# A graph network's tile sums taken from one merged list of tile-chunk pairs, with each layer as one stage

### Which function is being tuned?

```python
# first network: one step with batch norm
msg = node_feats[src] + edge_feats
agg_mean = segment_sum(msg, dst, N) / maximum(deg, 1.0)[:, None]
h = (1.0 + eps[0]) * node_feats + agg_mean
h = relu(_batchnorm(h @ W1 + b1, gamma1, beta1))
h = relu(_batchnorm(h @ W2 + b2, gamma2, beta2))
...
# second network: three layers, all outputs kept
for l in range(3):
    out1 = _seg_mean((h @ lin1_w[l].T)[src], dst, n)
    out2 = _seg_mean((h @ lin2_w[l].T)[dst], src, n)
    h = relu(h @ root_w[l].T + root_b[l] + out1 + out2)
    xs.append(h)
return concatenate(xs, axis=-1) @ final_w.T + final_b
```

### Which lines change?

A tile is now every 400th node (node n lies in lane n div 400 of tile n mod 400), so there are 400 tiles in 50 groups of eight. All pairs of a tile and a chunk that can share an edge are put in one list of 400 + 196 - 1 = 595, in order of both; pair p is one one-hot product, added into the tile's place in a ring of four PSUM banks. The places, the chunks and the counts to wait for are read by TensorE into registers, ten for every four pairs. ScalarE takes a finished group from the ring, times 1/degree, and clears the bank. The carried sums, their scan and their spill to DRAM are gone. A layer is one stage of two passes over the list: in the first the root product of a group follows 25 steps of eight pairs later, in the second the turning and the next layer's product. The transposed rows of a layer are stored for the next layer's root product instead of being turned again. In the first network the gather adds into the edge attributes in the DMA, the pairs are summed in that stage, and `mix_nodes` loads the finished means.

```diff
N = 50000
 E = 25000
 C = 196
+B = 4
+CG = C // B
+Q = 125
+T = N // Q
 J = 8
 H = J // 2
-G = 49
-T = G * J
-B = C // G
-NP = T * P
-LAST = (N - (G - 1) * P * J) // J
+G = T // J
+NP = P * T
 PAD = NP - 1
+PAIRS = T + C - 1
+BATCHES = (PAIRS + 3) // 4
+HOTS = (PAIRS + 7) // 8
+LAG = (C + J - 1) // 8
...
+    w = table.shape[1] * J
+    v = table.rearrange("(p t) d -> p (t d)", t=T)
+    return v[:, g * w:(g + 1) * w] if isinstance(g, int) else v[:, bass.ds(g * w, w)]
...
+class Pairs:
...
+    def clear(self, t):
+        t.wait_ge(self.zeroed, 1)
+        for n in range(BANKS):
+            self.nc.tensor.matmul(self.ring[:, n * 512:(n + 1) * 512], self.k.ident[:, :], self.zeros[:, :], start=True, stop=True).then_inc(self.free, 1)
+    def match(self, dve, d, n):
+        at = d * HOTS + n
+        if at >= 3:
+            before = (at - 3) // HOTS, (at - 3) % HOTS
+            dve.wait_ge(self.done, before[0] * BATCHES + min(2 * before[1] + 2, BATCHES))
+        self.nc.vector.tensor_tensor(self.oh[:, at % 3], self.k.lanes[:, :].unsqueeze(1).to_broadcast([P, 8, P]),
+                                     self.k.match[:, d, 8 * n:8 * n + 8].unsqueeze(2).to_broadcast([P, 8, P]), ALU.is_equal).then_inc(self.hot, 1)
+    def add(self, t, d, n, msg, starts=None):
+        at = d * HOTS + n
+        for b in (2 * n, 2 * n + 1):
+            if b >= BATCHES:
+                continue
+            why = "worked out from ranks, clamped to the tables"
+            _, places = self.nc.values_load_multi_w_load_instructions(self.k.pair[0:1, d, b, 4:8], engines=[t.engine], min_val=0, max_val=(8 * BANKS - 1) * D, skip_runtime_bounds_check_because=why)
+            _, chunks = self.nc.values_load_multi_w_load_instructions(self.k.pair[0:1, d, b, 0:4] if starts is None else starts[0:1, b, :], engines=[t.engine], min_val=0, max_val=msg.shape[1] - msg.shape[1] // C, skip_runtime_bounds_check_because=why)
+            _, waits = self.nc.values_load_multi_w_load_instructions(self.k.pair[0:1, d, b, 8:10], engines=[t.engine], min_val=1, max_val=2 * max(CG, G))
+            t.wait_ge(self.arrived, waits[0])
+            t.wait_ge(self.free, waits[1])
+            t.wait_ge(self.hot, at + 1)
+            for q in range(4):
+                if 4 * b + q < PAIRS:
+                    last = self.nc.tensor.matmul(self.ring[:, bass.ds(places[q], D)], self.oh[:, at % 3, 4 * (b % 2) + q, :], msg[:, bass.ds(chunks[q], D)], start=False, stop=True, skip_group_check=True)
+            last.then_inc(self.done, 1)
+    def empty(self, act, d, g, to, emptied):
+        _, full = self.nc.values_load_multi_w_load_instructions(self.k.full[0:1, d, g:g + 1], engines=[act.engine], min_val=1, max_val=2 * BATCHES)
+        act.wait_ge(self.done, full[0])
+        bank = (d * G + g) % BANKS * 512
+        for j in range(J):
+            last = self.nc.scalar.activation(to[:, j * D:(j + 1) * D], self.ring[:, bank + j * D:bank + (j + 1) * D], ACT.Copy, scale=self.k.inv[:, d, g * J + j:g * J + j + 1])
+        last.then_inc(emptied, 1)
+        act.wait_ge(emptied, d * G + g + 1)
+        self.nc.scalar.copy(self.ring[:, bank:bank + 512], self.zeros[:, :]).then_inc(self.free, 1)
+class Gather:
+    def __init__(self, nc, s, arrived):
+        self.nc, self.arrived = nc, arrived
...
+    def fetch(self, pool, n, to, table, index, add=False):
...
+            self.nc.gpsimd.indirect_dma_start(out=to(q), out_offset=None, in_=table, in_offset=bass.IndirectOffsetOnAxis(ap=index(q), axis=0),
+                                              **({"compute_op": ALU.add} if add else {})).then_inc(self.landed[n % 4], 16)
+    def count(self, pool, n):
+        wait_apart(pool, self.landed[n % 4], (n // 4 + 1) * 16 * B, self.arrived)
+def first_edges(nc, k, so, table, own, mean_tab):
...
+        pr = Pairs(nc, k, s)
+        ga = Gather(nc, s, pr.arrived)
...
+        ranks_at = [n * HOTS // CG for n in range(CG)]
...
+                for n in range(CG):
+                    if n >= 4:
+                        pool.wait_ge(ga.landed[n % 4], n // 4 * 16 * B)
+                    ga.fetch(pool, n, lambda q: own[:, B * n + q, 0:D], table, lambda q: so.other[:, B * n + q:B * n + q + 1], add=True)
+                    if n >= 1:
+                        ga.count(pool, n - 1)
+                ga.count(pool, CG - 1)
...
+                pr.clear(t)
...
+                for n in range(HOTS):
+                    for r in range(CG):
+                        if ranks_at[r] == n:
+                            rk.prefix(t, r, r % 4)
+                    pr.add(t, 0, n, rows_of, so.first_rows)
+            @block.vector
+            def _(dve):
+                pr.zero(dve)
+                rk.second_start(dve)
+                for n in range(HOTS):
+                    for r in range(CG):
+                        if ranks_at[r] == n:
+                            rk.one_hot(dve, r, r % 4)
+                    pr.match(dve, 0, n)
+                    for r in range(CG):
+                        if ranks_at[r] == n - 1:
+                            rk.read(dve, r, r % 4)
+                for r in range(CG):
+                    if ranks_at[r] == HOTS - 1:
+                        rk.read(dve, r, r % 4)
+                rk.spots(dve)
...
+                act.wait_ge(pr.zeroed, 1)
+                for g in range(G):
+                    if g >= 4:
+                        act.wait_ge(stored[g % 4], g // 4 * 16)
+                    pr.empty(act, 0, g, mean[:, g % 4, :], emptied)
+                    act.dma_start(rows(mean_tab, g), mean[:, g % 4, :]).then_inc(stored[g % 4], 16)
...
+MEANS = 29
+AHEAD = 6
...
+def layer_steps(nc, k, layer, m_tab, t_tab, next_m, next_t, z_tab, y_tab, out):
...
+            def _(pool):
+                for n in range(2 * CG):
+                    d, c = n // CG, n % CG * B
+                    if n >= 4:
+                        pool.wait_ge(ga.landed[n % 4], n // 4 * 16 * B)
+                    if d == 1:
+                        pool.wait_ge(pr.done, min((c + B - 1 + T - 1) // 4 + 1, BATCHES))
+                    ga.fetch(pool, n, lambda q: msg[:, (c + q) * D:(c + q + 1) * D], table, lambda q: k.other[:, d, c + q:c + q + 1])
+                    if n >= 1:
...
+                def root(g):
+                    t.wait_ge(t_loaded[g % AHEAD], (g // AHEAD + 1) * 16)
+                    if g >= 2:
+                        t.wait_ge(y_added, 2 * g - 2)
+                        t.wait_ge(z_part, 2 * g - 2)
+                    for q in range(H):
+                        at = nc.tensor.matmul(two[g % 2][:, q * 4 * D:(q + 1) * 4 * D], turned_in[:, g % AHEAD, q * P:(q + 1) * P], k.root(layer), start=True, stop=True)
+                    at.then_inc(rooted, 1)
+                def turn(g):
+                    t.wait_ge(summed, g + 1)
+                    if g >= 2:
...
+                    for q in range(H):
+                        at = nc.tensor.transpose(ps_t[:, g % 2 * 512 + q * P:g % 2 * 512 + (q + 1) * P], mean[:, z_of(g), 2 * q * D:2 * (q + 1) * D], k.ident[:, :])
+                    at.then_inc(turned, 1)
+                def product(g):
+                    t.wait_ge(kept, g + 1)
+                    if g == 0:
+                        t.wait_ge(y_added, 2 * G)
+                        t.wait_ge(z_part, 2 * G)
...
+                    for q in range(H):
+                        if g >= 1 and q % 2 == 0:
+                            t.wait_ge(m_kept, 2 * g - 1 + q // 2)
+                        at = nc.tensor.matmul(ps_w[:, q * 4 * D:(q + 1) * 4 * D], rows_t[:, g % 3, q * P:(q + 1) * P], k.lin(layer + 1), start=True, stop=True)
+                        if q % 2 == 1:
+                            at.then_inc(made, 1)
+                pr.clear(t)
+                for n in range(HOTS):
+                    pr.add(t, 0, n, msg)
+                    if n >= LAG:
+                        root(n - LAG)
+                for n in range(HOTS + 3):
+                    if n < HOTS:
+                        pr.add(t, 1, n, msg)
+                    if LAG + 3 <= n:
+                        product(n - LAG - 3)
+                    if LAG <= n < HOTS:
+                        turn(n - LAG)
...
+                def add_root(g):
+                    dve.wait_ge(rooted, g + 1)
+                    dve.wait_ge(emptied, g + 1)
+                    dve.wait_ge(y_loaded[g % AHEAD], (g // AHEAD + 1) * 16)
+                    v = two[g % 2][:, :].rearrange("p (j w) -> p j w", j=J)
+                    zt, yt = tiles(mean[:, g % MEANS, :]), tiles(y[:, g % AHEAD, :])
+                    for h in range(2):
+                        j = slice(h * H, (h + 1) * H)
+                        nc.vector.tensor_tensor(yt[:, j, :], v[:, j, 0:D], yt[:, j, :], ALU.add).then_inc(y_added, 1)
+                        nc.vector.tensor_tensor(zt[:, j, :], v[:, j, D:2 * D], zt[:, j, :], ALU.add).then_inc(z_part, 1)
+                    dve.wait_ge(z_part, 2 * g + 2)
```

(180 more changed lines are left out.)

816 lines of the change are left out of this document (236 added, 580 removed).

### Where does the old version spend its time?

The page is one execution under the profiler, slowest core; times in us unless marked ns, Lnnn a source line. Parts: engine busy times, 40 slices in busy tenths (PEclk is TensorE's granted clock), DMA queues, the critical chain, the costliest instruction groups (busy, mean ns, idle before and its releaser), DMA issues. The chain is left out here.

```text
span 4170.3 us, 73083 instructions
## 1 busy us (share of the span) xinstructions
PE 3016.9 (72%) x15507; PEld 2345.0 (56%) x15508; DVE 2965.3 (71%) x6960; ACT 1262.8 (30%) x4366; POOL 1829.7 (44%) x1968
## 2 busy tenths in 40 slices
PE   6641334877989777576894987759949877598588
PEld 2110002445743355465794986659849766598577
DVE  9963985889966786345986864468968544787786
ACT  0000210113434466111331771113328511132253
POOL 1002774761100377577772007777600277776000
PEclk9875555558999888687665998966669988566686
DMA  0002432112335699575453667745537677345354
GB/s 18 19 19 58 143 122 82 26 23 84 111 101 138 183 327 294 157 235 179 140 160 131 239 250 231 233 131 158 160 144 262 242 226 237 90 147 151 115 166 140
DMA packets 339490, 633.15 MB, mean 152 GB/s; under 512 B 67013, under 2 KB 86147, under 8 KB 338867
## 3 DMA queue, kind: packets, MB, share of 16 engines
q1 hardware_dynamic: 264899, 541.08, 38.9%
q0 software_dynamic: 56448, 52.30, 6.7%
q10 hardware_dynamic: 18032, 38.54, 2.5%
HBM read 309.80 MB, written 321.88 MB: 151 GB/s over the span
## 5 line engine op out<-in xcount | busy, mean ns | idle before, releaser
L750 POOL DMA_INDIRECT msgs_of<-m_tab,kept_other x1176 | 1189.5, 1011 | 979.1 <-POOLq L84 622.5
L1176 DVE TENSOR_TENSOR edges_z<-edges_ps_w,kept_root_b 128x256 f32<-128x256 f32 x294 | 124.9, 425 | 441.8 <-PE edges_ps_w L1164 431.4
L325 POOL DMA_INDIRECT sorted<-attr_attr,early_spot x196 | 193.1, 985 | 430.6 <-POOLq L84 371.2
L1164 PE MATMUL edges_ps_w<-kept_wt,edges_pairs_sb 128*128 128x256 f32 x1176 | 355.7, 455 | 2.0 <-ACT edges_pairs_sb L1076 2.0
L325 POOL DMA_INDIRECT sorted<-early_pay,early_spot x196 | 205.3, 1048 | 289.3 <-POOLq L84 229.9
L835 PE MATMUL both_ps_agg<-msgs_of,both_oh 128*128 x1176 | 221.7, 351 | 123.2 <-DVE both_oh L819 122.8
L682 PE MATMUL edges_ps_r<-msgs_of,edges_oh_b 128*128 (+1 forms) x1176 | 179.9, 303 | 163.2 <-DMA msgs_of<-m_tab,kept_other 153.0
L835 PE MATMUL comb_ps_agg<-msgs_of,comb_oh 128*128 x1568 | 202.7, 287 | 108.5 <-DVE comb_oh L819 108.3
L1164 PEld LDWEIGHTS edges_ps_w<-kept_wt,edges_pairs_sb 128*128 128x128 f32 x1176 | 255.5, 228 | 43.7 <-ACT edges_pairs_sb L1076 3.2
L835 PEld LDWEIGHTS both_ps_agg<-msgs_of,both_oh 128*128 128x128 f32 x1176 | 206.5, 263 | 129.6 <-issue 129.6
L682 PEld LDWEIGHTS edges_ps_r<-msgs_of,edges_oh_b 128*128 128x128 f32 x1176 | 167.0, 219 | 183.8 <-issue 174.6
(11 more groups left out here) (275 smaller groups left out, 6922.2 us busy)
## 6 DMA issues: line engine op xcount, KB each, us to landing
m_tab<-comb_m SPq DMA_DIRECT2D x98, 512.0 KB
edges_hin<-tab SPq DMA_DIRECT2D x147, 256.0 KB
edges_y<-y_tab SPq DMA_DIRECT2D x147, 256.0 KB
y_tab<-edges_y SPq DMA_DIRECT2D x147, 256.0 KB
z_tab<-edges_z SPq DMA_DIRECT2D x147, 256.0 KB
both_zin<-z_tab SPq DMA_DIRECT2D x147, 256.0 KB
z_tab<-both_zin SPq DMA_DIRECT2D x147, 256.0 KB
m_tab<-fin_m SPq DMA_DIRECT2D x49, 512.0 KB
```

Source lines behind the costliest of these rows:

```text
L325: self.nc.gpsimd.indirect_dma_start(out=self.so.tables[self.d], out_offset=bass.IndirectOffsetOnAxis(ap=self.so.spot[:, c:c + 1], axis=0), ...
L750: self.nc.gpsimd.indirect_dma_start(out=self.k.msg[self.d][:, c * D:(c + 1) * D], out_offset=None, in_=self.table, in_offset=bass.Indirect ...
L1164: last = self.nc.tensor.matmul(self.ps[h][:, 2 * q * self.W:2 * (q + 1) * self.W], self.tn.sb[:, s % self.tn.slots, (2 * h + q) * P:(2 * h ...
L1176: self.nc.vector.tensor_tensor(tiles(self.z[:, s % 2, c]), v[:, :, D:2 * D], self.k.root_b[:, self.layer, :].unsqueeze(1).to_broadcast([P, ...
```

### How long did it take before?

| what | value |
|---|---|
| time, median of 3 (lowest to highest) | 4175.48 us (4155.68 to 4214.3) |
| profiled execution: its time, its span | 4172.1 us, 4170.3 us |
| TensorE matmul busy | 3016.9 us, 72% of the span |
| TensorE weight load busy (overlaps the matmuls) | 2345.0 us, 56% |
| VectorE busy | 2965.3 us, 71% |
| ScalarE busy | 1262.8 us, 30% |
| GpSimd busy | 1829.7 us, 44% |
| TensorE granted clock, mean | 0.758 |
| DMA | 633.15 MB, mean 152 GB/s |

### Did it help?

The kernel now needs 43.7% more time.

The changed kernel takes 6002.51 us (median of four runs, 5995.43 to 6007.79) against 4167.24 us: 1.437 times the time before, with a 95% interval of 1.426 to 1.449. It is clearly slower.

The account below looks back on a forecast made before the run. Gathers (515 us a layer) and TensorE (508) were taken as near-equal bounds, with TensorE holding the last two thirds of each pass. From 4175 us, less 525 (layers) and 95 (mixing), plus 30 (first gather's stage): 3585 us, between 3300 and 3950.

Parts of the forecast that it names:

- A layer falls from 822 to 588 us and some 60 of waits; slower only if the reads do not hide.: Three layers: passes of about 86 + 193 and 86 + 223 us make 588, plus 60; saves about 175 us each, 525 together.
- The side named as the way to a slower time: TensorE's reads and waits not hidden: one us exposed on 298 batches, layer about 850 us, time about 4220; slower's chance 0.06.
- The size of one read.: TensorE in the layers: ten register reads and three waits per four pairs, set against 0.95 us of products; no duration per read.
- Some 60 us for waits between engines and for start and drain.: In each layer: start, drain and waits between engines add some 60 us to the 588 us of its two passes.
- Mixing falls from 265 to about 170 us.: Mixing stage: it loses its pairs, so its 265 us become about 170, counted as 95 us saved.
- The first gather's stage grows by some 30 us.: First gather's stage: it takes over the pairs from mixing and grows by some 30 us.
- The gathers bound a layer from below at 515 us.: GpSimd's gathers in the layers: 258 us for each of six, so a layer falls towards 2 x 258 = 515 us.
- All other stages keep their time, and so are not in the sum.: Outside layers, mixing and the first gather's stage: the sum 4175 - 525 - 95 + 30 has no term for other stages.

### Why was the prediction wrong?

The main cause of the loss is the reading of the pair list into registers on TensorE's own queue. For every four products the queue runs three reads (medians 667, 621 and 538 ns) and two checks of 151 ns, 2.1 us without gaps, where about 0.95 us of products was put down; with the gaps, batches of pure pair work start 4.02 and 2.64 us apart in turn. With the list written in as constants, and every product, gather and wait kept, the kernel took 4107.61 us instead of 6002.51.

- *A layer falls from 822 to 588 us and some 60 of waits; slower only if the reads do not hide.* This is the step that failed. The sum took the reads as hidden and gave no reason. The kernel before reads too, once for every four of the products whose place it looks up (median 334 ns), and there next to no idle time of TensorE ahead of such products is issue (0.3 us in the layers' second stages). The prediction counted ten words, but not what each of the three reads costs and that they follow each other. The side named as the way to a slower time, one us exposed for each of 298 batches and 4220 us in all, was the right mechanism and too small: a layer came to 1286 us, against 744 with no reads, so 1.8 us a batch was exposed ((1286 - 744) / 298). Its price did not come out of its own terms either: 588, 60 and 298 us make 946 us a layer, not 850, and about 4480 us in all. In pure pair work eight pairs took 6.66 us where 1.90 us was put down.
- *The size of one read.* The prediction had no duration for it. Padding the record from 10 words to 12 alone took the time to 5242 us: in records of 10 words every second read of four words, 8 bytes off a multiple of 16 by the record's length, took about 1.0 us, the others 0.33 us. Replacing the third read and its checks by constants as well took it to 4319 us.
- *Some 60 us for waits between engines and for start and drain.* Too small by what VectorE's order costs. In the second pass VectorE makes the one-hot of a step after it has copied the products of the step before, so TensorE waits for it in nearly every step. In the changed kernel this wait (212 us in all layers) is small beside the 1114.5 us of issue. With no reads a layer took 744 us; with the one-hot made a step earlier as well, 615 us (from 1885.7 to 3730.9 us for three), and the kernel 3727 us. So the forecast 647 us a layer (588 and 60) was enough for TensorE's and the gathers' work with their small waits; the reads and this order came on top of it.
- *Mixing falls from 265 to about 170 us.* It took 295 us. The work did shrink (VectorE from 226 to 110 us busy), but the whole stage ran at a granted clock of 0.50, the lower of the two levels (1.2 GHz of 2.4), against 0.97 before: products of 500 columns took 1077 ns, those of 512 columns before 615 ns (means). With 24 dense products ahead of it, behind a wait for its third group's means, and no reads, the stage took 196 us at 0.93. The forecast did not ask whether the clock of the stage would stay when its pairs left.
- *The first gather's stage grows by some 30 us.* It grew from 294 us to 665. With no reads it takes 395 us, so most of it is the same cause. The rest goes with the gather that adds, though no run put the plain gather back: one issue took 1547 ns against 944 before (medians), and 196 of them with 0.3 us between make 362 us, an estimate of what the stage cannot fall under.
- *The gathers bound a layer from below at 515 us.* The size held in the changed kernel: its layers' gathers took 1222.7 us busy and 306.9 of issue, 510 us a layer. With no reads and the earlier one-hot they took 1366.6 and 310.2 us, 559 us a layer, and a layer 615 us; why an issue took longer there was not tried.
- *All other stages keep their time, and so are not in the sum.* The sum left out the stretch between the second product and the layers: it took 274 us before and 314 us with no reads and the earlier one-hot. Why it grew was not tried.

Put together, 6002 less 1895 (reads) less 380 (order on VectorE) less 100 (clock in mixing) is 3627 us, an estimate since the last two were not run together, near the 3585 us predicted. That nearness is partly luck, as errors of the sum offset each other: the layers come out some 96 us under the forecast (615 against 647 each), the first gather's stage some 76 over it (400 against 324), the stretch ahead of the layers 40 and mixing 26 over. What cost the 1835 us stood between the pieces of work and was not in the sum.

### What carries over to other kernels?

Cost the queue of an engine like an engine: list what it must execute in order between two products, with a duration for each from the trace, before calling any of it hidden. Reads that are hidden at one for four products need not be at three. Here every second record began 8 bytes off a multiple of 16, and a pad of two words was worth an eighth of the time. When two stages are merged, look in each engine's order for work that another engine's next step needs and that stands behind a wait for the output of its last one.

### What did the runs show of the hardware?

- A read of four words from SBUF into TensorE's registers took 0.33 us in records of 12 words (median 332 ns), where all begin alike against a multiple of 16 bytes; in records of 10 words, where every second one begins 8 bytes off the others, it took 0.33 and about 1.0 us in turn (median 667). Two words took 0.54 us in both.
- The Trainium skill, in "DMA: Bandwidth & Descriptors", section "Latency and other measured facts", gives `tensor_load` a floor of about 600 ns. The traces here do not agree: 0.33 us for four aligned words, in the kernel before as well (334 ns), so there is no such floor for these reads, and where the words begin changes the time threefold.
- TensorE stayed at the lower clock for a whole stage in which it was busy for 276 of 295 us. With a wait and 24 dense products ahead of it the same stage had a mean of 0.93. In the kernel before, this stage had its pair products in it and 0.97.
- An indirect gather that adds to what is in SBUF took GpSimd 1547 ns an issue, one that only writes 944 ns (medians; 128 rows of 256 bytes each).
